# All loads on one queue with the tokens in front, and all of x transposed and multiplied by c0B ahead of the first layer's weights

## The chip, the cores and the metric

The kernel runs on one core of one Trainium2 chip. The metric is the time of one execution on the device in microseconds (us), as the median of several runs. Engines are named as in the profile: PE is TensorE (matmuls), PEld its weight loads, DVE is VectorE, ACT is ScalarE, POOL is GpSimd, SP is SyncE, which here only issues DMAs. A name with a q behind it (SPq, ACTq) is the instruction stream of that engine that issues transfers.

## What is computed

Input x is 1024 tokens (32 batches of 32) by 512 features, in float32. Two layers follow one another, each of them a low-rank adapter chosen by an id of the batch, followed by a gated mixture of low-rank experts, with the result added to x:

```python
x = x + _L0_ffn_ref(_L0_cond_ref(x, L0_cond_A, L0_cond_B, itok_B_3_7), L0_ffn_W_base, L0_ffn_b_base, L0_ffn_W_router, L0_ffn_A, L0_ffn_B)
x = x + _L1_ffn_ref(_L1_cond_ref(x, itok_B_0_7, L1_cond_W, L1_cond_Wr, L1_cond_A, L1_cond_B), L1_ffn_A, L1_ffn_B, L1_ffn_Wr)
```

For layer 0 this comes down to: h = x times the 128 rows of c0B (8 adapters of rank 16), of which a mask keeps the 16 that belong to the token's batch (called H below); then H times M1, where M1 is c0A times the base matrix f0W; and beside it the router's logits and the experts' products from H times a narrow matrix, of which the two best experts are kept (the "gate"), multiplied by f0B. Layer 1 is folded in the same manner into one matrix Q (512 by 204) that is applied to the new x.

## The kernel before

**Tiles and halves.** The tokens are 8 tiles of 128; tiles 0 to 3 are half 0, tiles 4 to 7 half 1. The features are 4 chunks of 128. Every matrix that PE contracts over features must first be transposed: four PE transposes of 128x128 fill one PSUM bank, ACT copies the bank to a rounded high part (`hi`), and DVE subtracts that from the bank for the low part (`lo`). A product is then three passes, hi by hi, hi by lo, lo by hi (`split_products`, lines 708, 712 and 716). For the x tiles ACT also copies the bank in full (`x_full`). A "fill" is one such use of a bank. `FILLS` lists, for each of six banks, which fills it takes in which order; `fill(name)` makes PE wait until the fill before in the same bank has been read. `SPLITS` is the order in which `hi` and `lo` parts are finished, since one semaphore each counts them.

**Order.** Each engine's program is one list written out by hand, and the engines wait on each other's semaphores. PE runs in program order, so what a wait holds back is everything behind it. PE's list of before begins:

1. `warm(6)`: six 128x128 float32 matmuls on a constant (12 records, line 744), with nothing loaded yet.
2. Transposes (line 698) of c0B, x0, x1, x2, x3; the ids are spread by two small matmuls (line 750).
3. `h0(0, ...)`: half 0 of x times c0B, in two groups of two tiles. DVE masks it into H (`H_half(0)`).
4. Transposes of f0W (16), f0A (4), the "small" (4) and the "rows" (4), each behind its load.
5. The product c0A by f0W that gives M1, and the narrow one; ACT copies M1 and `M1_narrow`.
6. Transposes of x4 and x5, `log0(0)` (the logits and expert products of half 0, line 761), transposes of x6 and x7.
7. c1W and c1B products (lines 877 and 881), transposes of f0B and c1A, `h0(1, ...)` for tiles 4 to 7 in three passes of four 512-column matmuls, the transposes of the gated products `a0`, of f1B, and `log0(1)`.
8. `x1T(0, ...)`: layer 0's result for half 0, in four chunks of six matmuls. From here on the change touches nothing in PE's list.

**Loads.** SP issues c0B, x2, x3, the two ids, f0W, c0A, f0A, five small pieces of `rows_sb`, then x4 to x7 as one transfer of 1024 KB (semaphore `xh1`), then c1W, f0B, c1A, c1B and f1B. ACT issues x0 and x1 before its first computation (lines 323 and 324). Every tile of x and each of c0B, c0A, f0A, f0B, c1A, c1B is 256 KB; f0W and c1W are 1024 KB. POOL repacks c0A, f0B, c1B and f1B after their loads (line 314).

## Time and profile before

| | |
|---|---|
| median of 3 runs | 70.0 us (69.94 to 70.03) |
| the profiled execution | 70.08 us, of which the span of instructions is 68.2 us |
| PE busy | 63.8 us, 94% of the span |
| DVE, ACT, POOL busy | 44.1, 29.6, 3.9 us |
| chain of work that ended last | PE 93% |
| bytes moved | 8.24 MB, of which 6.07 MB are read from HBM |

The span runs from the first instruction of any engine to the last. Positions in the trace are microseconds from its start. A busy share counts overlapping instructions once; the chain gives the time from one instruction's end to the next one's, so its durations add up.

### The profile page before, as it was taken

The numbers are of one execution on the slowest core, as the hardware profiler recorded it, in microseconds if no ns is written. First come the engines' busy times: TensorE is split into PE (matmuls) and PEld (weight loads), VectorE is DVE, ScalarE is ACT, GpSimd is POOL, SyncE is SP. The second block draws the span as 40 slices with busy tenths as digits, with TensorE's granted clock in tenths as the row PEclk, the third lists the DMA queues.
The fourth block names the chain that finished last, engine by engine and source line by source line (L and its number), as shares of the span: only waits on it lengthen the run. The fifth ranks groups of instructions, "written<-read, shape, count | busy, mean of one in ns | idle before, by whom it ended". The sixth has DMA issues, their size and how long they took to land.

```text
span 68.2 us, 1139 instructions
## 1 busy us (share of the span) xinstructions
PE 63.8 (94%) x404; PEld 57.3 (84%) x404; DVE 44.1 (65%) x147; ACT 29.6 (43%) x64; POOL 3.9 (6%) x16
## 2 busy tenths in 40 slices
PE   3999999999999999999999999999999999999900
PEld 3988999788999998888789999888998989796800
DVE  4106974990479860573797845999689869976410
ACT  0707994990689519589110003103010322557720
POOL 4500003000004300000000000000000000000000
PEclk9999999999999999999999999999999999999998
DMA  0899999999992000000000000000000000076674
GB/s 0 270 379 263 352 327 267 312 433 399 275 254 37 0 0 0 0 0 10 10 0 0 0 0 0 0 0 0 0 0 0 10 0 0 0 289 240 239 294 167
DMA packets 7329, 8.24 MB, mean 121 GB/s; under 512 B 4036, under 2 KB 4296, under 8 KB 7196
## 3 DMA queue, kind: packets, MB, share of 16 engines
q1 hardware_dynamic: 6892, 7.52, 35.2%
q10 hardware_dynamic: 432, 0.66, 2.7%
q8 instruction: 3, 0.05, 0.3%
q14 instruction: 2, 0.02, 0.1%
HBM read 6.07 MB, written 2.10 MB: 120 GB/s over the span
## 4 chain that ended last, share of the span: by engine, by line
PE 93%; ACT 1%; issue 0%; DVE 0%
PE c L787 16%; PE t L698 12%; PE c L698 7%; PE w L708 7%; PE w L712 7%; PE w L716 7%; PE w L877 5%; PE w L744 4%; PE c L761 3%; PE c L708 3%; PE c L712 3%; PE c L716 3%; PE w L813 3%; PE c L813 3%; PE c L797 3%; PE w L827 1%
## 5 line engine op out<-in xcount | busy, mean ns | idle before, releaser
L787 PE MATMUL c<-Q,xT 128*128 128x204 f32 x64 | 11.9, 337 | 0.0
L787 PEld LDWEIGHTS c<-Q,xT 128*128 128x128 f32 x64 | 10.9, 190 | 0.1
L332 ACT ACTIVATE expd<-shifted 128x32 f32<-128x32 f32 (+2 forms) x8 | 1.8, 220 | 11.1 <-DVE shifted L550 11.1
L575 DVE SCALAR_TENSOR_TENSOR gated<-picked,inv,c 128x128 f32<-128x128 f32 (+1 forms) x24 | 6.4, 322 | 0.2
L698 PE MATMUL t<-ident,gated 128*128 128x128 f32 (+1 forms) x24 | 4.2, 277 | 0.0
L364 ACT CAST gatedT_hi<-t 128x512 fp32r<-128x512 f32 x2 | 1.2, 585 | 6.9 <-PE t L698 6.9
L698 PEld LDWEIGHTS t<-ident,gated 128*128 128x128 f32 (+1 forms) x24 | 2.8, 130 | 1.6 <-DVE gated L575 1.0
L744 PE MATMUL w<-gatedT 128*128 128x128 f32 x12 | 2.9, 435 | 1.1 <-DVE gatedT L613 1.1
L589 DVE SCALAR_TENSOR_TENSOR xT<-c,bcol,xT 128x512 f32<-128x512 f32 x4 | 2.9, 747 | 1.5 <-PE c L716 1.5
L877 PE MATMUL w<-ppT,c1W_sb 128*128 128x68 f32 x32 | 3.7, 274 | 0.0
L877 PEld LDWEIGHTS w<-ppT,c1W_sb 128*128 128x128 f32 x32 | 3.7, 192 | 0.0
L372 ACT COPY gatedT<-t 128x256 f32<-128x256 f32 (+1 forms) x3 | 1.3, 443 | 5.3 <-PE t L698 5.2
L589 DVE SCALAR_TENSOR_TENSOR xT<-w,bcol,xT 128x512 f32<-128x512 f32 x4 | 3.0, 748 | 0.9 <-PE w L716 0.8
L744 PEld LDWEIGHTS w<-gatedT 128*128 128x128 f32 x12 | 2.6, 330 | 1.0 <-DVE gatedT L613 1.0
L477 DVE TENSOR_TENSOR xTs_lo<-t,xTs_hi 128x512 fp32r<-128x512 f32 x4 | 2.7, 687 | 0.7 <-ACT xTs_hi L345 0.7
L477 DVE TENSOR_TENSOR f0WT_lo<-c,f0WT_hi 128x512 fp32r<-128x512 f32 x4 | 2.6, 685 | 0.3 <-ACT f0WT_hi L355 0.3
L477 DVE TENSOR_TENSOR c0BT_lo<-t,c0BT_hi 128x512 fp32r<-128x512 f32 x1 | 0.7, 692 | 3.2 <-ACT c0BT_hi L379 3.2
L477 DVE TENSOR_TENSOR xTs_lo<-c,xTs_hi 128x512 fp32r<-128x512 f32 x4 | 2.7, 686 | 0.1
L698 PE MATMUL t<-ident,x_sb 128*128 128x128 f32 x16 | 2.7, 310 | 0.0
L351 ACT COPY xT<-c 128x512 f32<-128x512 f32 x4 | 2.3, 612 | 0.9 <-DVE xTs_lo L477 0.9
L477 DVE TENSOR_TENSOR gatedT_lo<-t,gatedT_hi 128x512 fp32r<-128x512 f32 x2 | 1.4, 692 | 2.0 <-ACT gatedT_hi L364 2.0
L351 ACT COPY xT<-t 128x512 f32<-128x512 f32 x4 | 2.4, 610 | 0.3 <-DVE xTs_lo L477 0.3
(151 smaller groups left out, 152.2 us busy)
## 6 DMA issues: line engine op xcount, KB each, us to landing
out_dram<-out_sb SPq DMA_DIRECT2D x7, 256.0 KB, 2.0
f0W_sb<-in_L_ffn_W_base_dram SPq DMA_DIRECT2D x1, 1024.0 KB, 7.2
x_sb<-in_x_dram SPq DMA_DIRECT2D x1, 1024.0 KB, 7.9
c1W_sb<-in_L_cond_W_dram SPq DMA_DIRECT2D x1, 1024.0 KB, 11.1
x_sb<-in_x_dram ACTq DMA_DIRECT2D x2, 256.0 KB, 3.9
x_sb<-in_x_dram SPq DMA_DIRECT2D x2, 256.0 KB, 4.4
c0B_sb<-in_L_cond_B_dram SPq DMA_DIRECT2D x1, 256.0 KB, 3.1
c0A_sb<-in_L_cond_A_dram SPq DMA_DIRECT2D x1, 256.0 KB, 8.1
```

Of the source, the lines that this page charges most:

```text
L351: nc.scalar.copy(xT[:, :, i * P:(i + 1) * P], cols(t, P)).then_inc(xT_ready, 1)
L477: return nc.vector.tensor_tensor(lo, full, hi.bitcast(F32), ALU.subtract).then_inc(lo_ready, 1)
L575: last = nc.vector.scalar_tensor_tensor(out=gated[:, tiles[k], 0:e * R].rearrange("p (e r) -> p e r", r=R), in0=pk[:, k, :].unsqueeze(2).t ...
L589: nc.vector.scalar_tensor_tensor(out=xT[:, j, s], in0=x1T_bank(h, j)[:, :], scalar=bcol[:, j:j + 1], in1=xT[:, j, s], op0=ALU.add, op1=ALU ...
L698: last = nc.tensor.transpose(dst[0:m, c * k:(c + 1) * k], s, ident[0:k, 0:k])
L708: nc.tensor.matmul(dst, a[c][0], b[c][0], start=start and c == 0, stop=False, skip_group_check=True)
L712: nc.tensor.matmul(dst, a[c][1], b[c][0], start=False, stop=False, skip_group_check=True)
L716: last = nc.tensor.matmul(dst, a[c][0], b[c][1], start=False, stop=stop and c == n - 1, skip_group_check=True)
L744: nc.tensor.matmul(wide[1][:, 0:P], gatedT1[:, 0:P], gatedT1[:, 0:P], start=True, stop=True)
L787: last = nc.tensor.matmul(cbank[i // TPB][:, o:o + NQ], xT[:, c, i * P:(i + 1) * P], Q[:, c, :], start=(c == 0 and i % TPB == 0), stop=(c ...
L813: nc.tensor.matmul(b[:, at:at + P], xT[:, c, i * P:(i + 1) * P], ident[:, :], is_transpose=True, start=(at == 0), stop=False, skip_group_c ...
L877: last = nc.tensor.matmul(wide[1][:, c * NPP:(c + 1) * NPP], c1W_sb[:, j, c * P:(c + 1) * P], ppT[:, j, :], start=(j == 0), stop=(j == C - ...
```

## The change

- **Loads:** ACT issues none of them any more. SP issues x0, x1, c0B, x2, x3, the two ids, then x4 and x5 as one transfer of 512 KB (`x45`), x6 and x7 as another (`x67`), and only then f0W, c0A, f0A, the rows, c1W and the rest as before.
- **PE:** `warm(4)` in place of `warm(6)`. Transposes in the order x0, x1, c0B, x2, x3, x4; then the ids and `h0(0)`; then x5, x6, x7 and at once `h0(1)`; then f0W and what belongs to it. f0B's transposes come ahead of `log0(0)`, `log0(1)` follows directly, then c1A's transposes. `a0` is transposed between c1W's and c1B's products.
- **ACT and DVE:** their lists are put into the order of PE's. Both H halves are split before M1. DVE starts the gate of half 1 two steps ahead of the `a0` split.
- **Banks:** `FILLS` and `SPLITS` are rewritten to match, with a wait in `log0` and the low part of f0B in `x1T` to match.

```diff
--- before.py
+++ after.py
@@ -57,16 +57,16 @@
     assert ER == P and 2 * ER4 == P and D == 4 * P and TPB * NQ <= 512 and TILES == 8
 
 
-    FILLS = [["c0B", "x3", "small", "x5", "a0", "b0", "b1", "b2", "m6"],
-             ["x0", "f0A", "x4", "f1B", "a1", "m0", "m1", "m7"],
-             ["x1", "fW0", "rows"], ["x2", "fW1"], ["fW2", "x6", "c1A"], ["fW3", "x7", "f0B"]]
+    FILLS = [["x0", "x5", "fW2", "f0B", "c1A", "f1B", "b0", "b1", "b2", "m6"],
+             ["x1", "x6", "fW3", "a0", "a1", "m0", "m1", "m7"],
+             ["c0B", "x7"], ["x2", "fW0", "small"], ["x3", "fW1", "rows"], ["x4", "f0A"]]
 
     COPIED = ["f0A", "small", "rows", "f0B", "c1A", "f1B", "b0", "b1", "b2"]
 
     XS = [f"x{i}" for i in range(TILES)]
 
-    SPLITS = ["c0B", "x0", "x1", "x2", "x3", "fW0", "c0A", "fW1", "fW2", "fW3", "H0", "M1", "x4", "x5", "x6", "x7", "f0B", "a0", "H1", "f1B", "a1", "m0",
-              "m1", "m6", "m7"]
+    SPLITS = ["x0", "x1", "c0B", "x2", "x3", "x4", "x5", "x6", "x7", "c0A", "fW0", "fW1", "fW2", "fW3", "H0", "H1", "M1", "f0B", "a0",
+              "f1B", "a1", "m0", "m1", "m6", "m7"]
 
     with ExitStack() as ctx:
         def sb(name, shape, dt=F32):
@@ -157,7 +157,7 @@
         cbank = [bank(f"c{i}") for i in range(TILES // TPB)]
         tbank = [bank("t0"), bank("t1"), *cbank]
 
-        ld = {k: sem("ld_" + k) for k in ("c0B", "x0", "x1", "x2", "x3", "xh1", "c0A", "f0W", "f0A", "rows", "ids",
+        ld = {k: sem("ld_" + k) for k in ("c0B", "x0", "x1", "x2", "x3", "x45", "x67", "c0A", "f0W", "f0A", "rows", "ids",
                                           "f0B", "c1W", "c1A", "c1B", "f1B")}
         filled = [sem(f"filled{k}") for k in range(len(FILLS))]
         emptied = [sem(f"emptied{k}") for k in range(len(FILLS))]
@@ -259,12 +259,16 @@
 
         @block.sync
         def _(sp):
+            sp.dma_start(x_sb[:, 0, :], x_tok[:, 0, :]).then_inc(ld["x0"], 16)
+            sp.dma_start(x_sb[:, 1, :], x_tok[:, 1, :]).then_inc(ld["x1"], 16)
             sp.dma_start(c0B_sb[:, :], er_rows(c0B)).then_inc(ld["c0B"], 16)
             sp.dma_start(x_sb[:, 2, :], x_tok[:, 2, :]).then_inc(ld["x2"], 16)
             sp.dma_start(x_sb[:, 3, :], x_tok[:, 3, :]).then_inc(ld["x3"], 16)
             sp.dma_start(ids_i[:, 0:NB], ids0.rearrange("(a b) -> a b", a=1).to_broadcast([BPT, NB])).then_inc(ld["ids"], 16)
             sp.dma_start(ids_i[:, NB:NB + TILES], ids1.rearrange("(i q) -> q i", q=BPT),
                          allow_slow_non_contiguous=True).then_inc(ld["ids"], 16)
+            sp.dma_start(x_sb[:, 4:6, :], x_tok[:, 4:6, :]).then_inc(ld["x45"], 16)
+            sp.dma_start(x_sb[:, 6:8, :], x_tok[:, 6:8, :]).then_inc(ld["x67"], 16)
             sp.dma_start(f0W_sb[:, :, :], f0W.rearrange("(k p) d -> p k d", p=P)).then_inc(ld["f0W"], 16)
             sp.dma_start(c0A_sb[:, :, :, :].rearrange("p e j r -> p e (j r)"), four_rows(c0A)).then_inc(ld["c0A"], 16)
             sp.dma_start(f0A_sb[:, :], er_rows(f0A)).then_inc(ld["f0A"], 16)
@@ -273,7 +277,6 @@
             sp.dma_start(rows_sb[F0WR_AT:F0WR_AT + E, :], f0Wr).then_inc(ld["rows"], 16)
             sp.dma_start(rows_sb[C1WR_AT:C1WR_AT + E, :], c1Wr).then_inc(ld["rows"], 16)
             sp.dma_start(rows_sb[B_AT:NR, 0:P], f0b.rearrange("(c p) -> c p", p=P)).then_inc(ld["rows"], 16)
-            sp.dma_start(x_sb[:, HALF:TILES, :], x_tok[:, HALF:TILES, :]).then_inc(ld["xh1"], 16)
             sp.dma_start(c1W_sb[:, :, :], c1W.rearrange("(p j) d -> p j d", j=C)).then_inc(ld["c1W"], 16)
             sp.dma_start(f0B_sb[:, :, :, :].rearrange("p e j r -> p e (j r)"), four_rows(f0B)).then_inc(ld["f0B"], 16)
             sp.dma_start(c1A_sb[:, :], er_rows(c1A)).then_inc(ld["c1A"], 16)
@@ -320,9 +323,6 @@
 
         @block.scalar
         def _(act):
-            act.dma_start(x_sb[:, 0, :], x_tok[:, 0, :]).then_inc(ld["x0"], 16)
-            act.dma_start(x_sb[:, 1, :], x_tok[:, 1, :]).then_inc(ld["x1"], 16)
-
             exps_done = [0]
 
             def exps(e, tiles, slot=0):
@@ -375,18 +375,26 @@
                 act.wait_ge(y_done, i + 1)
                 nc.scalar.copy(out_sb[:, i, :], y_bank(i)[:, :]).then_inc(y_out, 1)
 
+            x_tile(0)
+            x_tile(1)
+            x_full(0)
             t = take("c0B")
             nc.scalar.copy(c0BT[0][:, :, :], cols(t, ER)).then_inc(hi_ready, 1)
-            for i in range(HALF):
+            x_tile(2)
+            x_tile(3)
+            x_tile(4)
+            x_full(1)
+            x_full(2)
+            x_full(3)
+            for i in (5, 6, 7):
                 x_tile(i)
-            for i in range(HALF):
+            for i in (4, 5, 6):
                 x_full(i)
-            f0W_chunk(0)
             act.wait_ge(ld["c0A"], 16)
             nc.scalar.copy(c0A_split[0][:, :, :, :], c0A_sb[:, :, :, :].rearrange("p e j r -> p j e r")).then_inc(hi_ready, 1)
-            for j in range(1, C):
+            for j in range(C):
                 f0W_chunk(j)
-            H_half(0)
+            x_full(7)
             t = take("f0A")
             free("f0A", nc.scalar.copy(f0T_narrow[:, :, 0:ER], cols(t, ER)))
             t = cols(take("small"), NO4)
@@ -395,31 +403,25 @@
             t = cols(take("rows"), NR)
             nc.scalar.copy(bcol[:, :], t[:, 0, B_AT:NR])
             free("rows", nc.scalar.copy(Q[:, :, ER:ER + E], t[:, :, C1WR_AT:C1WR_AT + E]))
+            H_half(0)
+            H_half(1)
             act.wait_ge(m1_wide_done, 1)
             nc.scalar.copy(M1[0][:, :], wide[1][:, :]).then_inc(hi_ready, 1)
             act.wait_ge(m1_narrow_done, 1)
             nc.scalar.copy(M1_narrow[:, :], cbank[3][:, 0:N0]).then_inc(narrow_ready, 1)
-            x_tile(4)
-            x_tile(5)
-            x_full(4)
-            x_tile(6)
-            x_tile(7)
-            exps(E, HALVES[0])
-            x_full(5)
-            x_full(6)
-            x_full(7)
 
             t = take("f0B")
             free("f0B", nc.scalar.activation(o4(BT_full[:, :]), cols(t, P), ACT.Copy, scale=L0_SCALE))
             act.wait_ge(emptied[fill_bank("f0B")], copied_count("f0B"))
             nc.scalar.copy(f0BT[0][:, :], BT_full[:, :]).then_inc(hi_ready, 1)
+            exps(E, HALVES[0])
+            t = take("c1A")
+            free("c1A", nc.scalar.copy(Q[:, :, 0:ER], cols(t, ER)))
+            gated_T("a0", HALVES[0])
+            exps(E, HALVES[1])
             act.wait_ge(qp_done, 1)
             nc.scalar.copy(Q[:, :, ER + E:NQ], cols(wide[1], NPP))
             nc.scalar.activation(c1BP[:, :], wide[1][:, bp_at:bp_at + NPP], ACT.Copy, scale=L1_SCALE).then_inc(qp_ready, 1)
-            t = take("c1A")
-            free("c1A", nc.scalar.copy(Q[:, :, 0:ER], cols(t, ER)))
-            gated_T("a0", HALVES[0])
-            H_half(1)
 
             act.wait_ge(lo_ready, split_count("f0B"))
             t = take("f1B")
@@ -427,7 +429,6 @@
             act.wait_ge(emptied[fill_bank("f1B")], copied_count("f1B"))
             nc.scalar.copy(f1BT_hi2[ER4:P, :], BT_full[0:ER4, :])
             nc.scalar.copy(f1BT_hi2[0:ER4, :], BT_full[0:ER4, :]).then_inc(hi_ready, 1)
-            exps(E, HALVES[1])
             gated_T("a1", HALVES[1])
             exps(E, GROUPS[0])
             gated_T1("b0", GROUPS[0])
@@ -616,12 +617,14 @@
             dve.wait_ge(consts_made, 3)
             nc.vector.tensor_copy(part_f[:, :], part_i[:, :]).then_inc(setup_step, 1)
             nc.vector.tensor_copy(expert_f[:, :], expert_i[:, :]).then_inc(setup_step, 1)
+            x_tile(0)
+            x_tile(1)
             low_T("c0B", c0BT[1][:, :, :], c0BT[0][:, :, :], ER)
             dve.wait_ge(ld["ids"], 32)
             dve.wait_ge(setup_step, 3)
             nc.vector.tensor_copy(ids_f[0:BPT, :], ids_i[:, :]).then_inc(ids_ready, 1)
-            for i in range(HALF):
-                x_tile(i)
+            x_tile(2)
+            x_tile(3)
             dve.wait_ge(ids_spread, 1)
             nc.vector.tensor_scalar(mask0[:, :], wide[1][:, ids_at:ids_at + NB], -float(R), part_f[:, 0:1], ALU.mult,
                                     ALU.add).then_inc(setup_step, 1)
@@ -635,23 +638,25 @@
             nc.vector.scalar_tensor_tensor(out=mask0[:, :], in0=mask0[:, :], scalar=-0.5, in1=below[:, :], op0=ALU.is_gt,
                                            op1=ALU.mult).then_inc(setup_step, 1)
 
+            x_tile(4)
             dve.wait_ge(setup_step, 7)
             H_half(0)
-            f0W_low(0)
+            for i in (5, 6, 7):
+                x_tile(i)
+            H_half(1)
             low("c0A", c0A_split[1][:, :, :, :], c0A_sb[:, :, :, :].rearrange("p e j r -> p j e r"), c0A_split[0][:, :, :, :])
-            for j in range(1, C):
+            for j in range(C):
                 f0W_low(j)
             H_low(0)
+            H_low(1)
             low("M1", M1[1][:, :], wide[1][:, :], M1[0][:, :])
-            x_tile(4)
-            x_tile(5)
             dve.wait_ge(consts_made, 4)
-            interleave(gate0(0), x_tiles(6, 7))
+            interleave(gate0(0))
             low("f0B", f0BT[1][:, :], BT_full[:, :], f0BT[0][:, :])
-            H_half(1)
+            second = gate0(1)
+            run(second, 2)
             gated_low("a0", HALVES[0])
-            H_low(1)
-            interleave(x1T_half(0), gate0(1))
+            interleave(x1T_half(0), second)
             low("f1B", f1BT_lo[0:ER4, :], BT_full[0:ER4, :], f1BT_hi2[0:ER4, :])
             gated_low("a1", HALVES[1])
             interleave(gate1(0))
@@ -753,9 +758,10 @@
             def log0(h):
 
                 pe.wait_ge(H_ready, h + 1)
-                if h == 1:
-                    for n in ("c1A", "f0B"):
-                        pe.wait_ge(emptied[fill_bank(n)], copied_count(n))
+                if h == 0:
+                    pe.wait_ge(xT_ready, full_count(7))
+                else:
+                    pe.wait_ge(emptied[fill_bank("rows")], copied_count("rows"))
                 for i in HALVES[h]:
                     o = (i % TPB) * N0
                     last = nc.tensor.matmul(cbank[i // TPB][:, o:o + N0], H_full[:, i * P:(i + 1) * P], M1_narrow[:, :],
@@ -774,7 +780,7 @@
                     w = slice(j * P, (j + 1) * P)
                     split_products(b, [part(M1, slice(None), w)], [part(H, slice(None), s)], True, False)
                     split_products(b, [part(f0BT, slice(None), w)], [part(gatedT, slice(None), s)], False, True,
-                                   None, [f"a{h}"], [f"a{h}"]).then_inc(x1T_done, 1)
+                                   "f0B", [f"a{h}"], [f"a{h}"]).then_inc(x1T_done, 1)
 
             def log1_part(tiles, chunks):
 
@@ -828,16 +834,25 @@
                                          skip_group_check=True).then_inc(y_done, 1)
 
             pe.wait_ge(warm_made, 1)
-            warm(6)
+            warm(4)
             pe.wait_ge(consts_made, 1)
-            pe.wait_ge(ld["c0B"], 16)
-            done("c0B", transposes(fill("c0B"), C, lambda c: c0B_sb[:, c * P:(c + 1) * P]))
-            for i in range(HALF):
-                pe.wait_ge(ld[f"x{i}"], 16)
-                x_tile(i)
+            for n in ("x0", "x1", "c0B", "x2", "x3"):
+                pe.wait_ge(ld[n], 16)
+                if n == "c0B":
+                    done("c0B", transposes(fill("c0B"), C, lambda c: c0B_sb[:, c * P:(c + 1) * P]))
+                else:
+                    x_tile(XS.index(n))
+            pe.wait_ge(ld["x45"], 16)
+            x_tile(4)
             spread_ids()
             h0(0, range(0, TPB))
             h0(0, range(TPB, HALF))
+            x_tile(5)
+            pe.wait_ge(ld["x67"], 16)
+            x_tile(6)
+            x_tile(7)
+            pe.wait_ge(H_ready, 1)
+            h0(1, HALVES[1])
             pe.wait_ge(ld["f0W"], 16)
             for j in range(C):
                 f0W_T(j)
@@ -862,13 +877,14 @@
             for j in range(C):
                 last = nc.tensor.matmul(cbank[3][:, 0:N0], er(c0A_er, j), f0T_narrow[:, j, :], start=(j == 0), stop=(j == C - 1))
             last.then_inc(m1_narrow_done, 1)
-            pe.wait_ge(ld["xh1"], 16)
-            x_tile(4)
-            x_tile(5)
+            pe.wait_ge(ld["f0B"], 16)
+            pe.wait_ge(repacked, 2)
+            done("f0B", transposes(fill("f0B"), C, lambda j: er(f0B_er, j)))
             pe.wait_ge(narrow_ready, 1)
             log0(0)
-            x_tile(6)
-            x_tile(7)
+            log0(1)
+            pe.wait_ge(ld["c1A"], 16)
+            done("c1A", transposes(fill("c1A"), C, lambda c: c1A_sb[:, c * P:(c + 1) * P]))
 
             pe.wait_ge(ld["c1W"], 16)
             pe.wait_ge(lo_ready, split_count("M1"))
@@ -876,19 +892,14 @@
                 for j in range(C):
                     last = nc.tensor.matmul(wide[1][:, c * NPP:(c + 1) * NPP], c1W_sb[:, j, c * P:(c + 1) * P], ppT[:, j, :],
                                             start=(j == 0), stop=(j == C - 1), skip_group_check=True)
+            gated_T("a0", 1, HALVES[0])
             pe.wait_ge(repacked, 3)
             for j in range(C):
                 last = nc.tensor.matmul(wide[1][:, bp_at:bp_at + NPP], er(c1B_er, j), ppT[:, j, :], start=(j == 0),
                                         stop=(j == C - 1), skip_group_check=True)
             last.then_inc(qp_done, 1)
-            done("f0B", transposes(fill("f0B"), C, lambda j: er(f0B_er, j)))
-            pe.wait_ge(ld["c1A"], 16)
-            done("c1A", transposes(fill("c1A"), C, lambda c: c1A_sb[:, c * P:(c + 1) * P]))
-            h0(1, HALVES[1])
-            gated_T("a0", 1, HALVES[0])
             pe.wait_ge(repacked, 4)
             done("f1B", transposes(fill("f1B"), C, lambda j: er(f1B_er, j)))
-            log0(1)
             x1T(0, [0, 1, 2])
             pe.wait_ge(qp_ready, 1)
             x1T(0, [3])
```

## Rows read from the trace of the kernel before

**Rows 1.** The page: busy time by engine, and the share of PE on the chain.

```profile
PE 63.8 (94%) x404; PEld 57.3 (84%) x404; DVE 44.1 (65%) x147; ACT 29.6 (43%) x64; POOL 3.9 (6%) x16
...
PE 93%; ACT 1%; issue 0%; DVE 0%
```

**Rows 2.** The chain of waits in time order: start us, duration us, what.

```profile
1.05 2.93 PE w L744 x12
3.99 1.94 PE t L698 x8
5.93 1.22 PE c L698 x8
7.15 0.44 PE t L698 x4
7.58 0.15 PE w L750 x2
7.73 0.55 PE w L708 x4
...
10.65 1.94 PE c L698 x16
12.59 0.71 PE t L698 x4
...
13.31 0.70 PE t L698 x4
...
18.90 0.93 PE c L761 x8
...
20.70 3.52 PE w L877 x32
...
29.68 1.10 PE c L761 x8
```

**Rows 3.** Timeline of PEld, 11 to 16 us: start, duration, instruction, [idle before <-releaser].

```profile
12.55 0.56 PEld L698 LDWEIGHTS t<-ident,f0A_sb 128*128 128x128 f32 x4 [0.15 <-DMA f0A_sb<-in_L_ffn_A_dram]
13.31 0.56 PEld L698 LDWEIGHTS t<-ident,rows_sb 76*128 76x128 f32 x4 [0.20 <-DMA rows_sb<-in_L_ffn_b_base_dram]
```

**Rows 4.** Windows: stretch; busy us by engine, granted clock, DMA share, GB/s.

```profile
1.00:3.00 2.00, 1.95 (x9) 1.95 (x10) 0.76 (x4) 1.28 (x1) 1.30 (x7) 1.00 0.54 146
3.00:6.00 3.00, 2.99 (x15) 2.53 (x15) 0.27 (x1) 0.62 (x2) 0.00 (x0) 1.00 1.11 358
6.00:7.00 1.00, 1.00 (x9) 1.00 (x9) 0.99 (x3) 0.80 (x2) 0.00 (x0) 1.00 0.76 244
7.00:8.00 1.00, 1.00 (x12) 1.00 (x10) 0.91 (x3) 1.00 (x3) 0.00 (x0) 1.00 0.99 344
8.00:9.00 1.00, 1.00 (x11) 1.00 (x10) 1.00 (x3) 1.00 (x3) 0.00 (x0) 1.00 1.03 378
13.00:16.00 3.00, 2.99 (x19) 2.50 (x18) 2.48 (x5) 2.27 (x8) 0.00 (x0) 1.00 1.08 418
```

**Rows 5.** Timeline of SP's queue: when transfers were issued.

```profile
0.74 0.38 SPq L262 DMA_DIRECT2D c0B_sb<-in_L_cond_B_dram  x1
...
2.85 0.40 SPq L268 DMA_DIRECT2D f0W_sb<-in_L_ffn_W_base_dram  x1
```

**Rows 6.** DMA issues: queue, operation, count, KB each, us from issue to landing.

```profile
f0W_sb<-in_L_ffn_W_base_dram SPq DMA_DIRECT2D x1, 1024.0 KB, 7.2
...
c0B_sb<-in_L_cond_B_dram SPq DMA_DIRECT2D x1, 256.0 KB, 3.1
```

**Rows 7.** Timeline of PE, then of ACT, where a0's fill is copied.

```profile
28.64 0.60 PE L698 MATMUL t<-ident,gated 128*128 128x128 f32 x4
...
29.28 0.58 ACT L364 CAST gatedT_hi<-t 128x512 fp32r<-128x512 f32 x1 [1.05 <-PE t L698]
```

**Rows 8.** Timeline of DVE: the first and the last of half 0's gate.

```profile
20.32 0.25 DVE L539 COPY logits<-c 128x16 f32<-128x16 f32 x2
...
23.82 1.12 DVE L575 SCALAR_TENSOR_TENSOR gated<-picked,inv,c 128x128 f32<-128x128 f32 x4
```

## The prediction, made before the changed kernel was run

> **What bounds the kernel now.** I read the page first. PE is busy for 94% of the span and makes up 93% of the chain that ended last [rows 1]. No other engine comes near, so a change counts only by the PE time it removes and the PE idle time it makes or removes. Then the chain in time order [rows 2]: from 1.05 us on one PE piece follows the other without a hole. The reader is to see there also that four transposes take about 0.97 us at first (1.94 for eight) and 0.44 from 7.15 on. Then PEld's waits, which the merged PE pieces hide: 0.15 us for f0A and 0.20 us for the last of the rows [rows 3]. So in this stretch PE runs on the heels of the loads, and moving loads can open holes. Last the windows, for how fast bytes come in [rows 4], and the issues and landings [rows 5, 6].
>
> The sum is made against the profiled execution: 70.08 us, span 68.2, so 1.9 us lie outside the span and I keep them. It stands 0.08 above the median of 70.0, to which I carry the difference over. What I forecast is the moment at which `x1T(0)` starts. In before that is 29.68 + 1.10 = 30.78 us [rows 2]. Behind it PE's list is unchanged and without a hole to fill, so its length stays.
>
> **When x4 lands.** PE now transposes x0, x1, c0B, x2, x3 and x4 before `h0(0)`, and x4 comes with x5 in one transfer. Count bytes from the windows [rows 4]: 146 GB/s for 2 us and 358 for 3 us make 1.37 MB by 6.0; 244 in the next us makes 1.61 MB by 7.0; 344 more makes 1.95 MB by 8.0; 378 more makes 2.33 MB by 9.0. In both kernels the first five 256 KB blocks are x0 to x3 and c0B, 1.31 MB, in by about 5.85. Through x45 it is 1.835 MB: by this curve 7.65. The last byte is not yet the landing. c0B and x0 together (0.52 MB) are in at about 3.0 + 0.23/0.358 = 3.65, and c0B lands at 0.74 + 3.1 = 3.84 [rows 5, 6], 0.2 later. Through f0W it is 2.36 MB, in at about 9.1, and f0W lands at 2.85 + 7.2 = 10.05, 1.0 later. So x45 lands between 7.85 and 8.65 by this curve; 8.15 with 0.5 of lag. The curve has a slow stretch, 244 GB/s in 6:7. If that belongs to the start of f0W and not to the small id loads in front of it, x tiles flow at 358 to 418 GB/s (the latter from the stretch that holds x4 to x7 in before [rows 4]) and x45 lands at 7.1 to 7.3 plus 0.2 to 0.5, about 7.6. I take the middle of 8.15 and 7.6: 7.9. The bounds are 7.3 and 8.65.
>
> **The two warm-up matmuls and the first transposes.** Two of six `warm` matmuls less are 2.93/6 x 2 = 0.98 us less PE work, so PE is free at about 2.95. Of this nothing comes through. x0 alone is 0.26 MB, in at 2.8, landed at 3.0 to 3.3; x1, c0B, x2 and x3 follow at about 0.7 us each (0.26/0.358), and their transposes take 0.97 at most. x3 lands at about 5.85 + 0.3 to 0.5, and is transposed by about 6.9. Then PE waits for x45, about 1.0 us. What is saved in front lies inside this wait; the change in ACT's queue (two issues less) does too, and so does ACT's and DVE's splitting of x0 to x3.
>
> On two queues against one: [rows 4] show 358 GB/s in 3:6, when both queues fed the engines, and 378 and 418 later, when only SP's did. So one queue doesn't carry less. The Trainium skill agrees ("DMA: Bandwidth & Descriptors", Issuing engines are not separate DMA queues): transfers issued from several engines run on the same 16 DMA engines, and a second issuer saves only issue time. By that rule too the move from ACT to SP is worth nothing by itself; what changes is the order of arrival.
>
> **Step by step from x4.** Each line is the PE time, with the chain's durations [rows 2]:
>
> - x4's four transposes: 7.95 to 8.39 (0.44). The ids 0.15: `h0(0)` starts at 8.54, against 7.73. Of the 0.81 later, 0.44 are x4's transposes, which are saved further on. Net +0.37.
> - `h0(0)`: as before 10.65 - 7.73 = 2.92, to 11.46. x5, x6, x7: 3 x 0.44 = 1.31, to 12.77. x67 is the 2.36 MB mark at which f0W landed, 10.05, so it is no wait.
> - **A new wait.** `h0(1)` directly behind x7 needs x7's high part, which ACT can only copy once the bank is full. In before, `h0(0)` began with tiles 0 and 1 while x3 was still being copied, and `h0(1)` came long after x7. The nearest row is a0: its fill ends at 28.64 + 0.60 = 29.24, ACT copies from 29.28 for 0.58 to 29.86 [rows 7], 0.62 later; with the next weight load I take 0.70. Bounds 0.55 (ACT at once) and 0.95 (ACT finishes x6's copy first). The low part comes in time, since eight matmuls lie ahead of its first use. Net +0.70.
> - Half 1's H mask needs no wait of PE: `h0(1)` waits for H of half 0, which is read off its bank 0.7 after 11.46, while x5 to x7 are transposed.
> - f0W to rows: in before f0A took 0.71 and the small piece 0.70, because both stood at their loads [rows 2, 3]. Here f0W begins at 16.3, f0A at 18.2 and the small piece at 18.7. Through the rows it is 4.1 MB; from 2.33 MB at 9.0, and at no more than 244 GB/s, that is in by 16.3. f0A then takes what a quarter of f0W takes, 1.94/4 = 0.485, and the small piece about 0.46. Net -0.47. If DVE's split of f0W's first chunks is late there, 0.2 of this is lost: DVE has half 1's mask, c0A and chunk 0 ahead of the small piece, three operations of 0.6 to 0.7 in about 2.4 us, so it is close but holds.
> - M1 wide and narrow are unchanged. M1_narrow's copy on ACT is covered by f0B's four transposes, 0.44, in place of x4's and x5's 0.87. The copy is small, 0.3 with its wait; if the cover is too short, +0.1.
> - `log0(1)` directly behind `log0(0)` costs 0.93 as that does, against 1.10 in before. Net -0.17.
> - c1A, c1W, c1B, f1B: same work. `a0` between them needs half 0's gate. That took DVE 20.32 to 24.94, 4.6 us, with two x splits of 0.65 in between [rows 8], so about 3.4 by itself; between the two here lie `log0(1)`, c1A and c1W, 0.93 + 0.44 + 3.52 [rows 2], 4.9. Hidden by over 1 us. Without this cover it would be a wait of the difference.
>
> **Sum:** +0.37 + 0.70 - 0.47 - 0.17 = +0.43 us; `x1T(0)` starts at 31.2. The profiled execution would be 70.5, the median 70.0 + 0.43 = 70.4. Within this story the time is 70.1 to 71.1 (x45 at 7.6 to 8.65 is -0.3 to +0.75, the new wait -0.15 to +0.25).
>
> **The rivals.**
>
> *Early x45 (ends on the other side).* The wait ahead of x4 is the largest single loss. If x45 has landed when x3 is transposed, at about 6.9, x4 follows at once, and the warm-up's 0.98 us comes through: 1.0 us less than the sum, 69.4. It decides from a landing before about 7.45; then the loss of the new wait and the gains cancel. At 7.2 it is 69.7. For it speaks 418 GB/s in 13:16, against it the curve and that even at this rate the bytes end at 7.1. Time 69.4 to 69.85; chance 0.2.
>
> *Nothing to be measured.* x45 at 7.45 with the sum otherwise as told is 70.0. Within 0.2% (0.14 us), which is about what a measurement of this kernel can tell from no change: chance 0.13.
>
> *A clock that rises late.* Four transposes take 0.97 us up to about 6 and 0.44 from 7.15 [rows 2], so PE goes from its lower to its higher level in between, after a nearly unbroken run from 1.05 on. (The granted clock in the windows says 1.00 throughout [rows 4], so it is the durations that show it.) The change takes 0.98 us of warm-up away, and PE then stands by turns for x1, x2, x3 and over a microsecond for x45. If it rises only behind this wait, x4 costs 0.5 more and each microsecond of `h0(0)` in the low level 0.5 to 1 more: about +0.9, 71.3, up to 71.9. The Trainium skill says on this ("TensorE: Matmul & The Clock Gate", What's actually happening) that slow is the default state and that activity lifts it, which speaks against fewer warm-ups and holes; no run here shows it yet. Against it: by 6.9 PE would still have been busy for nearly as long. Chance 0.15.
>
> **How the numbers follow.** The told story has 0.52, at 70.4. Early 0.2, nothing 0.13, late clock 0.15. Slower is 0.52 + 0.15 = 0.67, within 0.2% 0.13, faster 0.20. The range goes from 69.6 (leaving out the best part of the early case) to 71.4 (half of the late clock).
>
> **What the profile after would show.** PE idle ahead of x4's transposes, released by the x_sb load, about 1 us; a second hole of 0.7 ahead of the 512-column matmuls of `h0(1)`, released by ACT's xTs_hi; no PEld wait for f0A and the rows; `log0` 16 matmuls in about 1.86; `x1T(0)` from 31.2 on; behind it 37.4 us to the span's end, as before (68.2 - 30.8). I would be wrong if x45's landing is not after 7.45, if transposes at 0.97 us for four last beyond 7 us, or if PE waits for DVE or ACT somewhere between f0W and `x1T`.

## The result and the profile after

The changed kernel takes 73.39 us in the median (72.48 to 75.06), against 69.97 us (69.94 to 70.03): a ratio of 1.0395, with a 95% interval of 1.034 to 1.045. Forecast was 70.4, with a range from 69.6 to 71.4. Some executions of one and the same kernel fall into a slower state, and a ratio is formed without them (here from 72.48, 72.65 and 73.08 us), so that by the ratio the loss is 2.8 us and by the medians 3.4. The direction was right, the size off by a factor of six to eight.

The first profile is of the execution of 75.06 us, the longest. So the sizes are read from a second profile of the same kernel (label e8 below): 73.78 us, 3.70 more than the 70.08 of the profile before.

The page of the first profile after, in the parts that answer to [rows 1]: busy time by engine, and the chain by engine.

```profile
PE 66.0 (90%) x400; PEld 59.1 (81%) x400; DVE 44.3 (61%) x147; ACT 29.9 (41%) x64; POOL 4.0 (5%) x16
...
PE 79%; DMA 8%; SPq 4%; ACT 3%; issue 1%
```

PE makes up 79% of the chain in place of 93%; transfers, SP's queue and ACT have come onto it. SP's 4% are its seven issues that stand ahead of x45's. And PE is busy for 66.0 us in place of 63.8, although the list has two warm-up matmuls less: the same work took longer.

PEld's timeline of the first profile after (start, duration, [idle before <-releaser]):

```profile
6.17 0.72 PEld L703 LDWEIGHTS c<-ident,c0B_sb 128*128 128x128 f32 x4 [1.27 <-DMA c0B_sb<-in_L_cond_B_dram]
...
9.84 0.72 PEld L703 LDWEIGHTS c<-ident,x_sb 128*128 128x128 f32 x4 [1.24 <-DMA x_sb<-in_x_dram]
```

The chain of waits in the second profile (e8), answering to [rows 2]; from SP's first issue to the last transposes before `x1T(0)`:

```profile
0.74 0.38 SPq L262
...
3.78 5.11 DMA x_sb<-in_x_dram
...
8.93 1.11 PE c L703 x4
10.04 0.28 PE w L755 x2
10.32 1.00 PE w L713 x4
11.32 0.85 PE w L717 x4
12.17 0.67 PE w L721 x4
12.84 0.47 PE w L713 x4
...
14.26 0.45 PE t L703 x4
14.73 1.57 ACT xTs_hi L345 x3
16.44 1.16 PE w L713 x4
...
19.48 0.95 PE c L703 x8
...
22.60 0.97 PE w L713 x4
...
26.33 0.44 PE t L703 x4
26.76 2.05 PE c L767 x16
28.81 0.44 PE t L703 x4
29.25 3.52 PE w L893 x32
...
34.05 0.44 PE t L703 x4
```

Read it in order of time. The chain begins on SP: x0, x1, c0B, x2, x3 and the two ids are issued one behind the other, 0.43 to 0.48 us from one block of 256 KB to the next, so that x45 is issued at 3.78. It lands 5.11 us later, and x4's fill starts at 8.93. The same pass over 256 columns takes 1.00, 0.85 and 0.67 us in the first group of half 0's product and 0.47 in the second: the first runs at PE's lower level (1.2 GHz), the second at the higher (2.4 GHz). Then ACT's copies of x5, x6 and x7 stand on the chain, since half 1's product waits for the last of them. `x1T(0)` begins at 34.05 + 0.44 = 34.49, in place of 30.78. The difference, 3.71, is the whole loss; behind it nothing moved, as 73.3 - 35.8 = 37.5 us in the first profile against 37.4 before shows too.

Windows of e8, answering to [rows 4]:

```profile
1.00:3.00 2.00, 1.95 (x8) 1.78 (x8) 0.76 (x4) 1.02 (x1) 1.31 (x7) 1.00 0.59 156
3.00:6.00 3.00, 2.52 (x12) 2.09 (x12) 0.65 (x1) 1.00 (x2) 0.00 (x0) 1.00 0.97 325
6.00:7.00 1.00, 1.00 (x6) 1.00 (x5) 0.73 (x2) 1.00 (x3) 0.00 (x0) 1.00 0.96 253
7.00:8.00 1.00, 1.00 (x6) 0.88 (x5) 0.77 (x2) 0.73 (x2) 0.00 (x0) 1.00 1.07 326
```

That is 1.87 MB by 8.0, against 1.95 MB before and 1.70 MB in the first profile after; how much this says is taken up below. The granted clock says 1.00 here as it did before, although PE ran at its lower level: in this stretch it is the durations that tell.

### The profile page after: what moved, and what is told of

Read it like the earlier page. It is cut to its first block, busy times and chain, and to the rows that moved or that the text cites. A ratio compares the mean times of both kernels' runs of the same rounds, so it can differ in the third digit from the quotient of the medians.

```text
span 73.3 us, 1135 instructions
## 1 busy us (share of the span) xinstructions
PE 66.0 (90%) x400; PEld 59.1 (81%) x400; DVE 44.3 (61%) x147; ACT 29.9 (41%) x64; POOL 4.0 (5%) x16
## 4 chain that ended last, share of the span: by engine, by line
PE 79%; DMA 8%; SPq 4%; ACT 3%; issue 1%
PE c L793 15%; DMA x_sb<-in_x_dram 8%; PE t L703 8%; PE w L713 8%; PE w L717 7%; PE w L721 7%; PE w L893 5%; PE c L703 4%; PE c L767 3%; PE c L713 3%; PE c L717 3%; PE c L721 3%; PE w L819 2%; PE c L819 2%; PE c L803 2%; ACT xTs_hi L345 2%
## 5 line engine op out<-in xcount | busy, mean ns | idle before, releaser
L504 DVE TENSOR_TENSOR H_full<-w,mask 128x512 f32<-128x512 f32 x2 | 1.4, 692 | 5.3 <-PE w L721 5.3
L345 ACT CAST xTs_hi<-t 128x512 fp32r<-128x512 f32 x4 | 2.2, 587 | 5.7 <-PE t L703 5.7
L703 PE MATMUL c<-ident,x_sb 128*128 128x128 f32 x16 | 3.6, 387 | 0.8 <-DMA x_sb<-in_x_dram 0.8
L713 PE MATMUL w<-xTs_hi,c0BT_hi 128*128 128x256 f32 (+1 forms) x12 | 3.2, 403 | 0.9 <-ACT xTs_hi L345 0.9
L703 PEld LDWEIGHTS c<-ident,x_sb 128*128 128x128 f32 x16 | 2.9, 205 | 1.2 <-DMA x_sb<-in_x_dram 1.2
L713 PEld LDWEIGHTS w<-xTs_hi,c0BT_hi 128*128 128x128 f32 x12 | 2.5, 271 | 1.2 <-issue 1.1
L345 ACT CAST xTs_hi<-c 128x512 fp32r<-128x512 f32 x4 | 2.4, 591 | 1.9 <-PE c L703 1.9
```

Of the source, the lines that this page charges most:

```text
L345: nc.scalar.copy(xTs[0][:, :, i * P:(i + 1) * P], cols(t, P)).then_inc(hi_ready, 1)
L703: last = nc.tensor.transpose(dst[0:m, c * k:(c + 1) * k], s, ident[0:k, 0:k])
L713: nc.tensor.matmul(dst, a[c][0], b[c][0], start=start and c == 0, stop=False, skip_group_check=True)
```

## The experiments

The times are medians of all executions of a run, four or more. The ratio is to the kernel before on the same chip (medians 69.97, 70.0, 70.06, 70.24 and 70.12 us in the five sets), formed as above; 0.01 of it is 0.7 us. PE's fill of x4 and the lower level's end are read from each run's one profile. The expectations name three theories: Q, one queue brings the loads later; K, PE's level rises late; O, the place of x4's transposes is what costs.

| label | what | us | ratio | x4's fill starts | lower level until about |
|---|---|---|---|---|---|
| (after) | changed kernel, first profile | 73.39 | 1.0395 | 9.84 | 14 |
| e8 | the same again | 74.64 | 1.0488 | 8.93 | 12.5 |
| e2 | six warm-ups | 73.95 | 1.0374 | 9.23 | 4 |
| e13 | holes filled | 72.99 | 1.042 | 9.80 | 5.5 |
| e1 | x0, x1 on ACT | 72.45 | 1.0363 | 9.1 | 8.5 |
| e12 | x1, x2 on ACT | 71.65 | 1.0246 | 8.32 | 7 |
| e15 | that and six warm-ups | 71.42 | 1.0183 | 8.30 | 6.5 |
| e3 | half 0's product ahead of x4 | 73.14 | 1.0428 | 11.4 | 7.5 |
| e5 | that, ACT and DVE in order | 71.57 | 1.0223 | 11.3 | 6 |
| e14 | half 1's product in two groups | 72.82 | none | 8.65 | 6.5 |
| e6 | e5, x0 and x1 on ACT, six warm-ups | 73.12 | 1.0448 | 13.2 | 11 |
| e7 | e6, two groups | 71.93 | 1.0294 | 12.4 | 4.5 |
| e10 | before's front, new order behind | 70.95 | 1.0131 | 10.7 | 7 |
| e9 | that, two groups | 69.58 | 0.9932 | 10.2 | 4 |
| e4 | kernel before, one queue | 71.41 | 1.0186 | | 5.5 |
| e11 | kernel before, four warm-ups | 70.68 | 1.0056 | | 9.5 |

The 95% intervals reach about 0.004 to 0.013 to either side, so the first five rows can't be told apart by their times.

### Late loads: the queues

**e1** issues x0 and x1 from ACT, with c0B then first on SP:

```diff
-            sp.dma_start(x_sb[:, 0, :], x_tok[:, 0, :]).then_inc(ld["x0"], 16)
-            sp.dma_start(x_sb[:, 1, :], x_tok[:, 1, :]).then_inc(ld["x1"], 16)
...
+            act.dma_start(x_sb[:, 0, :], x_tok[:, 0, :]).then_inc(ld["x0"], 16)
+            act.dma_start(x_sb[:, 1, :], x_tok[:, 1, :]).then_inc(ld["x1"], 16)
```

> The changed kernel with x0 and x1 issued by ACT again, all else as changed. Theory Q (one queue feeds the engines more slowly at the start: 61, 309, 217 and 250 GB/s in the first four microseconds of the changed kernel's profile, against 39, 254, 389 and 377 before): x4 lands by about 8, 1.5 to 2 us earlier than its 9.8, and the time falls by 1.5 us or more from 73.4. Theory K (the clock's late rise is the main cost, and holes and fewer warm-ups make it): x4 may land a little earlier, but the time falls by less than 1 us as long as PE still stands at its loads before 9 us. Theory O (the place of x4's transposes ahead of the first product is what costs): less than 0.5 us.

72.45 us (72.22 to 73.15), by the ratio no gain that could be told from none. It undoes less than it should, and PE's timeline tells why: x0 now lands beside c0B, and PE, which wants x0 first, starts on it at 4.59.

```profile
4.59 1.09 PE L704 MATMUL t<-ident,x_sb 128*128 128x128 f32 x4 [1.46 <-DMA x_sb<-in_x_dram]
5.86 1.11 PE L704 MATMUL t<-ident,x_sb 128*128 128x128 f32 x4 [0.17 <-DMA x_sb<-in_x_dram]
```

So the test mixed two things. **e12** keeps the order of arrival near PE's (x0, c0B, x3 on SP; x1, x2 on ACT):

```diff
-            sp.dma_start(x_sb[:, 1, :], x_tok[:, 1, :]).then_inc(ld["x1"], 16)
...
-            sp.dma_start(x_sb[:, 2, :], x_tok[:, 2, :]).then_inc(ld["x2"], 16)
...
+            act.dma_start(x_sb[:, 1, :], x_tok[:, 1, :]).then_inc(ld["x1"], 16)
+            act.dma_start(x_sb[:, 2, :], x_tok[:, 2, :]).then_inc(ld["x2"], 16)
```

> The changed kernel with x1 and x2 issued by ACT and x0, c0B, x3 by SP, so that two queues carry the front and PE's order of fills is still roughly that of arrival (with x0 and x1 on ACT, x1 came after c0B and x2 while PE stood for it). Theory Q: all of x0 to x3 and c0B land by about 6.3, x45 by 8.6, 0.5 to 1 us before the 9.1 to 9.9 of one queue, and the time is 72.0 to 72.5. If two queues carry no more than one, 73.4 as the changed kernel.

71.65 us (71.52 to 71.86), by the ratio 1.0 us less than the changed kernel's first set and 1.7 less than e8. PE's timeline of e12, and before it the chain's line for x45's load:

```profile
2.83 5.44 DMA x_sb<-in_x_dram
```

```profile
8.32 0.66 PE L704 MATMUL c<-ident,x_sb 128*128 128x128 f32 x4 [0.58 <-DMA x_sb<-in_x_dram]
```

x4's fill starts at 8.32, and at 8.30 in e15. With all loads on one queue it was 8.65, 8.93, 9.23, 9.80 and 9.84 in five profiles. Part of the gain is not the queue: this profile also has the lower level only until about 7.

Why does x45 land earlier? It is issued at 2.83 here and at 3.78 in e8, since SP has two issues fewer ahead of it: 0.95 us. From issue to landing it takes 4.8 to 6.0 us (mean 5.4) in the seven profiles with one queue and 5.2 to 6.2 (mean 5.5) in the seven with two. So the later landing is about as large as the later issue, and a slower flow of bytes isn't needed for it. The bytes that are in by 8.0 don't show one either: 1.70 to 2.02 MB with one queue, 1.83 to 2.12 with two, where e14, with one queue, has 2.02. No run delays the issues by themselves, so this stays a fit of sizes.

**e4** puts one queue under the kernel before, whose order is otherwise untouched (SP issues x0 and x1 behind c0B):

```diff
+            sp.dma_start(x_sb[:, 0, :], x_tok[:, 0, :]).then_inc(ld["x0"], 16)
+            sp.dma_start(x_sb[:, 1, :], x_tok[:, 1, :]).then_inc(ld["x1"], 16)
...
-            act.dma_start(x_sb[:, 0, :], x_tok[:, 0, :]).then_inc(ld["x0"], 16)
-            act.dma_start(x_sb[:, 1, :], x_tok[:, 1, :]).then_inc(ld["x1"], 16)
```

> The kernel before with x0 and x1 issued by SP behind c0B, nothing else changed. Theory Q: x0 and x1 land later than on ACT's queue, x2 and x3 too, PE gets holes among the first five fills and the time rises by 1 us or more from 70.0. Theories K and O: it has no holes as long as the bytes come at the same rate, so 70.0 within 0.3.

71.41 us, ratio 1.0186 (1.0119 to 1.0254), which is 1.3 us (0.8 to 1.8). PE's holes are not only in front, but go on to the rows at 15.5 us. PE's timeline of e4:

```profile
11.55 2.19 PE L698 MATMUL c<-ident,f0W_sb 128*128 128x128 f32 x16 [0.94 <-DMA f0W_sb<-in_L_ffn_W_base_dram]
14.04 0.75 PE L698 MATMUL t<-ident,f0A_sb 128*128 128x128 f32 x4 [0.29 <-DMA f0A_sb<-in_L_ffn_A_dram]
15.49 0.70 PE L698 MATMUL t<-ident,rows_sb 76*128 76x76 f32 x4 [0.70 <-DMA rows_sb<-in_L_ffn_b_base_dram]
```

This is the cleanest result of the set: the same bytes in the same kernel, with two issues moved from ACT to SP, cost 1.3 us. Here too the issues themselves are the nearest cause. In e4's chain f0W (line 270) is issued at 3.78 in place of 2.85 [rows 5], 0.93 later, and it lands at about 11.5 in place of 10.05.

```profile
3.78 0.41 SPq L270
```

This profile is of its longest execution, 72.25 us, so its holes are larger than the median's. The Trainium skill ("DMA: Bandwidth & Descriptors", Issuing engines are not separate DMA queues) has a second issuer save only the time that it takes to issue. The runs agree as far as they can tell: the 0.93 us of issue time lie inside the 0.8 to 1.8 us that two issues cost here, though not all of e4's delay in the profile (1.45 us at f0W) is accounted for by them.

### The low level: warm-ups and holes

**e2** puts the two warm-ups back:

```diff
-            warm(4)
+            warm(6)
```

> The changed kernel with six warm-up matmuls in place of four. Theory K: PE is busy from 1.05 to 4.0 without a hole, the transposes drop from 0.97 to 0.44 us for four before 8 us, and the time falls by 1 to 2 us to about 72. Theories Q and O: the loads are as late as without it and PE stands for them either way, so the time stays at 73.4 within 0.4.

73.95 us (72.42 to 75.28), by the ratio (1.0374) the same as the changed kernel. Its profile is clear on the mechanism: x0 and x1, eight transposes, take 1.21 us in place of 1.94, so the level rose at about 4 us, and x4 still starts at 9.23. That execution took 72.42.

**e13** fills the holes as well:

```diff
-            warm(4)
+            warm(6)
...
+                if n == "c0B":
+                    warm(2)
...
+            warm(4)
             pe.wait_ge(ld["x45"], 16)
```

> The changed kernel with six warm-ups in front, two more ahead of the wait for c0B and four more ahead of the wait for x4 and x5; loads and order as changed. They only fill time in which PE stood. Theory K (the low level is a loss of its own, of 1 us or more, made by holes): the level rises before 7 us, the time falls to about 72.3 and the spread of 72.5 to 76 closes. Theory Q alone: x4 lands at 9.1 to 9.9 and sets the time whatever PE does before; 73.0 to 73.5, and at most what the level costs behind x4.

72.99 us (72.85 to 73.31). The four executions lie close together, as theory K had it, but four can do so by luck. The gain does not come: x4's fill starts at 9.80, behind its load, as theory Q had it. PE's timeline of e13:

```profile
7.96 1.06 PE L749 MATMUL w<-gatedT 128*128 128x128 f32 x8
9.80 0.66 PE L703 MATMUL c<-ident,x_sb 128*128 128x128 f32 x4 [0.78 <-DMA x_sb<-in_x_dram]
```

**e15** makes e2's edit, six warm-ups in place of four, in e12:

> The changed kernel with x1 and x2 on ACT's queue and six warm-ups. With four it was 71.65, and its profile had the low level until about 6.5 us. Theory K: the level rises at about 4 us, but since x4's load sets the restart at 8.3 us, no more than 0.3 us comes of it: 71.3 to 71.7. If the two warm-ups are simply 0.98 us of work, 72 or more.

71.42 us, 0.2 to 0.4 less than e12 with overlapping intervals, as expected: in both profiles x4's load sets the restart, at 8.30 and 8.32, so the level in front is worth little.

**e11** does the opposite in the kernel before:

```diff
-            warm(6)
+            warm(4)
```

> The kernel before with four warm-up matmuls in place of six. c0B lands at 3.84 there, so PE gets a hole of about 0.7 us and does the same work behind it. Theory K (a hole and less work in front keep PE at its lower level longer): four transposes stay at 0.97 us beyond 7 us in the profile and the time is 70.5 or more, with a wider spread. If the rise comes at about 6 us regardless, 70.0 within 0.2.

70.68 us, ratio 1.0056 (1.0008 to 1.0103), with a spread to 71.7. PE does less and ends no earlier, if anything 0.4 us later. PE's timeline of e11 shows why. (A fill at the higher level has 0.60 us in a timeline, which counts the end of its last matmul, for the 0.44 that it has in the chain of [rows 2]; at the lower level it has 1.06 to 1.12.) Here c0B's fill starts no later than in before, but x3's is still slow, and the first pass of the product too:

```profile
3.96 1.09 PE L698 MATMUL t<-ident,c0B_sb 128*128 128x128 f32 x4 [0.83 <-DMA c0B_sb<-in_L_cond_B_dram]
...
7.42 1.06 PE L698 MATMUL t<-ident,x_sb 128*128 128x128 f32 x4
...
8.56 1.18 PE L708 MATMUL w<-xTs_hi,c0BT_hi 128*128 128x256 f32 x4
9.56 0.65 PE L712 MATMUL w<-xTs_hi,c0BT_lo 128*128 128x256 f32 x4
```

### The place of x4, and the wait for x7's high part

**e3** moves the ids and half 0's product ahead of x4's transposes on PE alone:

```diff
-            pe.wait_ge(ld["x45"], 16)
-            x_tile(4)
             spread_ids()
             h0(0, range(0, TPB))
             h0(0, range(TPB, HALF))
+            pe.wait_ge(ld["x45"], 16)
+            x_tile(4)
             x_tile(5)
```

> The changed kernel with the ids and the product of half 0 ahead of x4's transposes. PE then has 3 to 4 us of work while x4 and x5 arrive. Theory O: the hole of 0.84 us ahead of x4 and the wait for it go, and the time falls by 1.5 to 2.5 us, to about 71.4. Theory K: the same hole filled, and the clock rises earlier too, so 2.5 us or more, to about 70.8. Theory Q: the first hole (0.87 us ahead of c0B) stays and x0 to x3 are late, so about 1 us, to 72.4.

73.14 us, no gain. ACT still took x4's copy ahead of the full copies of x1 to x3. The bank of x6 needs that of x1, and the high parts of x5 to x7 stand behind all three, so the hole moved behind x4. The chain of e3 shows it, 3.5 us of ACT in a row:

```profile
12.04 0.58 ACT xTs_hi L345
12.62 1.47 ACT xT L351 x3
14.09 1.48 ACT xTs_hi L345 x3
15.57 0.14 issue
15.71 1.17 PE w L713 x4
```

**e5** has ACT copy x1 to x3 in full ahead of x4, and DVE mask half 0 ahead of x4's split (ACT's list, then DVE's):

```diff
-            x_tile(4)
             x_full(1)
             x_full(2)
             x_full(3)
-            for i in (5, 6, 7):
+            for i in (4, 5, 6, 7):
                 x_tile(i)
...
-            x_tile(4)
             dve.wait_ge(setup_step, 7)
             H_half(0)
-            for i in (5, 6, 7):
+            for i in (4, 5, 6, 7):
                 x_tile(i)
```

> The changed kernel (one queue, four warm-ups) with the ids and half 0's product ahead of x4's transposes, and now with ACT and DVE reordered too: x_full of tiles 1 to 3 and half 0's mask stand ahead of tile 4, so that nothing on them waits for x4 (in the first attempt x4's split stood in front and moved the hole from x4 to x6 and x7). Theory O+Q (x4's place costs its wait, about 2 us, and the late loads cost the rest): 71.0 to 71.7. Theory Q alone: the hole moves to x5 and the time stays above 72.5.

71.57 us, ratio 1.0223 (1.0139 to 1.0307): by the ratio 1.2 less than the changed kernel's first set, with the same single queue and the same four warm-ups. PE has the product's 2.9 us to do while x4 arrives. Of this 0.69 is lost again: with x0 and x1 first, DVE converts the ids (`ids_f`) only behind its work on x0, x1 and c0B, and PE, which now wants them ahead of x4, waits for it.

**e6** adds ACT's queue for x0 and x1 and six warm-ups, **e7** cuts half 1's product in two:

```diff
-            h0(1, HALVES[1])
+            h0(1, range(HALF, HALF + TPB))
+            h0(1, range(HALF + TPB, TILES))
```

> The same with x0 and x1 on ACT's queue again and six warm-ups. Every loss named except the wait for x7's high part is undone. Theory O+Q with K: PE has no hole before x7, x1T(0) starts near 31.0 to 31.3, and the time is 70.1 to 70.5 (0.7 for the wait of h0(1) against 0.6 of gains). If something of the new order itself costs, it is 71 or more.

> The same with half 1's product cut into two groups of two tiles, as half 0's is, so that it begins on tiles 4 and 5 while ACT copies tile 7. The wait of 0.7 to 0.9 us should go: 0.6 to 0.9 us less than the kernel of the line before, 69.4 to 69.7, that is at or a little under the 70.0 of the kernel before. If the wait only moves to the second group, no difference to the line before.

73.12 us, a clear miss, and 71.93. Two queues and six warm-ups made e5 worse by 1.6. The profiles show e1's mixture again: x0 starts at 4.63 and 4.76, x1 at 5.89 and 6.03, since x1 sits behind x0 on one queue while c0B and x2 pass on the other; in e6's profile the lower level then lasts until 11 us, and in e7's PE waits 1.24 us for DVE's `ids_f`. So what counts is when the fill that PE wants next arrives, not the number of queues alone.

**e9** and **e10** therefore take the front of the kernel before as it is (its loads up to x3, c0B first on PE, six warm-ups) and the new order from x4 on; e9 with half 1's product in two groups, e10 in one. Against e7, e9's edit is this, beside ACT's and DVE's lists and `SPLITS`:

```diff
-            for n in ("x0", "x1", "c0B", "x2", "x3"):
+            for n in ("c0B", "x0", "x1", "x2", "x3"):
```

> The front of the kernel before (c0B, x2, x3 on SP, x0 and x1 on ACT, six warm-ups, fills in the order c0B, x0 to x3, half 0's product ahead of x4) and the changed kernel's order from x4 on, with half 1's product in two groups. If late loads, a late clock and the wait for tile 7's high part are all that the change costs, PE has no hole over 0.3 us, x1T(0) starts 0.3 to 0.6 before 30.78, and the time is 69.4 to 69.8. If the order behind x4 costs something of its own, it is 70.5 or more.

> The same with half 1's product in one piece, as in the changed kernel. The wait for tile 7's high part alone, priced against the kernel of the line before: 0.7 to 1.0 us more, 70.2 to 70.7. If DVE or ACT would be late behind it anyway, less than 0.3.

e9 takes 69.58 us, ratio 0.9932 (0.9894 to 0.9971) over ten executions: 0.5 us faster than the kernel before, although PE still has a hole of 0.60 us ahead of x1, where none over 0.3 was expected. e10 takes 70.95, 1.4 more than e9 by the ratio. PE's timeline of e10, then of e9, where half 1's product begins:

```profile
12.05 0.60 PE L698 MATMUL c<-ident,x_sb 128*128 128x128 f32 x4
13.57 1.17 PE L708 MATMUL w<-xTs_hi,c0BT_hi 128*128 128x512 f32 x4 [0.93 <-ACT xTs_hi L346]
```

```profile
11.53 0.60 PE L698 MATMUL c<-ident,x_sb 128*128 128x128 f32 x4
12.07 0.72 PE L708 MATMUL w<-xTs_hi,c0BT_hi 128*128 128x256 f32 x4
```

From the start of x7's fill to the product it is 1.52 us in e10 and 0.54 in e9, a difference of 0.98. From x4's fill on, `x1T(0)` comes 0.9 us later in e10; the other 0.5 lie ahead of x4's fill (10.74 against 10.21), where the two kernels are the same and only the level's rise differs (7 us in e10's profile, 4 in e9's). So the edit is shown to be worth 0.9; why the medians differ by 1.4 stays open.

**e14** makes the same cut in the changed kernel alone:

> The changed kernel with half 1's product in two groups of two tiles, nothing else. The hole ahead of it (0.87 to 1.03 us in the profiles) goes: 0.8 to 1.0 us less than the changed kernel, 72.2 to 72.6 against 73.4. If something behind it was late anyway, less than 0.4.

72.82 us, from 70.95 to 74.54, a spread wider than the effect, so its median settles nothing. Its profile does. The chain of e14, x4's fill and the last one before `x1T(0)`:

```profile
8.65 0.65 PE c L703 x4
...
31.24 0.44 PE t L703 x4
```

From 8.65 to 31.24 + 0.44 = 31.68 it is 23.03 us. With the product in one piece and the level up it is 23.93 to 23.96 in four profiles (the table in the next section), so the cut is worth 0.92, as between e9 and e10.

**e8** is the changed kernel unaltered.

> The changed kernel once more, unaltered, for a profile beside the others: 73.0 to 73.5. If the late clock of its first profile (low level until 13.9 us) belongs to that execution only, PE's transposes reach 0.44 for four before 8 us in this one while x4 still waits for a load that lands after 9.

74.64 us (73.03 to 76.29). Its median missed the 73.0 to 73.5 expected, by its ratio it is 3.4 us slower than the kernel before, and the case of the second sentence did not come: here too the lower level lasted, until about 12.5 us.

## Why the prediction was wrong, step by step

The forecast had `x1T(0)` at 31.21; e8 has 34.49, 3.28 later:

| step | forecast | e8 | difference |
|---|---|---|---|
| x4's fill starts | 7.95 | 8.93 | +0.98 |
| x4's fill and the ids | 0.59 | 1.39 | +0.80 |
| `h0(0)` | 2.92 | 3.94 | +1.02 |
| x5 to x7 and the wait for x7 | 2.01 | 2.18 | +0.17 |
| `h0(1)` | 2.81 | 3.04 | +0.23 |
| f0W to rows | 3.20 | 3.12 | -0.08 |
| M1 wide, narrow, f0B | 4.14 | 4.16 | +0.02 |
| `log0(0)` and `log0(1)` | 1.86 | 2.05 | +0.19 |
| c1A to f1B | 5.73 | 5.68 | -0.05 |

How much of this is the level can be read by comparing profiles. From x4's fill to `x1T(0)` PE's list is the same in all of these:

| profile | x4's fill starts | `x1T(0)` starts | between |
|---|---|---|---|
| e2 | 9.23 | 33.16 | 23.93 |
| e12 | 8.32 | 32.27 | 23.95 |
| e13 | 9.80 | 33.75 | 23.95 |
| e15 | 8.30 | 32.26 | 23.96 |
| e8 | 8.93 | 34.49 | 25.56 |
| first profile after | 9.84 | 35.79 | 25.95 |

In the first four PE's level is up when x4's fill starts, in the last two it isn't. So the low level costs 1.61 us behind x4 in e8 and 2.00 in the first profile. The 3.28 of e8 are then 0.98 for the late x4, 1.61 for the level, and 0.69 for the rest.

- **When x4 lands: failed.** The forecast had 7.9, with 8.65 as the bound; seven profiles with one queue have 8.6 to 9.8. The step that fell is the one that put two issues moved from ACT to SP at nothing ("the move from ACT to SP is worth nothing by itself"). Each of them keeps SP for 0.47 us, so x45 is issued at 3.78 and not at 2.83, and with ACT taking two of the loads it lands at 8.1 to 9.1 in the profiles. The prediction names the issue time that a second queue saves, and then takes it for zero. e4 prices it at 1.3 us in a kernel with no other change. "So one queue doesn't carry less" compared 358 GB/s of two queues with 378 and 418 of one in a later stretch, with larger transfers; that didn't bear on the front, but the runs don't refute it either (the bytes by 8.0 overlap). And the last byte was not the landing: in e8 the curve has x45's bytes in at 7.9 and it lands at 8.89, the lag of 1.0 that I had seen at f0W and halved.
- **The level's rise: failed as a chance, right as a mechanism.** The likeliest case took it at 6 us, as before, and gave the late rise 0.15. It lasted beyond 12 us in both profiles of the changed kernel, at a cost of 1.61 and 2.00 us; the rival priced it at 0.9 up to 1.5. That transposes at 0.97 us would last beyond 7 us was one of the prediction's own signs of being wrong, and it came. "by 6.9 PE would still have been busy for nearly as long" did not hold: PE stood for c0B and for x4, and in e11 two warm-ups fewer, with the hole of 0.83 us that they leave, kept transposes slow until after 8 us. The Trainium skill's rule ("TensorE: Matmul & The Clock Gate", What's actually happening) is that slow is the default and activity lifts it. The traces agree with its direction: x4's four transposes, behind the holes, take 1.11 us in e8 and 0.66 in e2.
- **The warm-ups' 0.98 us buy nothing: right,** and perhaps short of the truth: taken from the kernel before they cost 0.4 us (0.1 to 0.7, e11).
- **The new wait for x7: right as a mechanism.** Priced by its removal it is 0.92 (e14) and 0.89 (e9 against e10), forecast 0.70 with a bound of 0.95; ACT copied three tiles, not one.
- **x4's fill behind a wait: missed.** It takes 0.66 us in the chain when PE has stood for it, also with the level up (e2, e13), for the 0.44 of the forecast.
- **f0W to rows without their load waits: right,** 3.12 for 3.20. **`log0(1)` directly behind `log0(0)`: missed,** 2.05 for 1.86. PE waits 0.16 us for ACT's `M1_narrow` there, for which the prediction had allowed 0.1.
- **Everything from c1A on: right.**

What stays open is how the median's 3.4 us divides, since only two executions of the changed kernel were profiled. As an estimate: 23.95 us behind x4's fill and the 39.3 from `x1T(0)` to the end (73.78 - 34.49) give 72.5 to 73.05 us with x4 at 9.23 to 9.80 and the level up. The three executions behind the ratio, 72.48 to 73.08, lie there, which fits late loads alone; the longer ones would have a late level too. That part is argued, not shown.

## What to carry to other kernels

A profile in which PE is dense and its weight loads wait 0.2 us for a transfer says that PE runs on the heels of the loads; there, price a new order by when each block that is wanted next has landed, with the largest lag seen, and not by the mean rate. Count the issues that stand ahead of it in its queue, too: here each took SP 0.47 us, and seven of them put x45's issue at 3.78. Don't judge one queue against two from a stretch with another size of transfer: the cheap test is to move two issues in the kernel before. And fill work that looks idle, such as warm-ups ahead of the first load, has to be priced by what the holes in its place do to PE's level.
